# Window attention with a depthwise convolution: head 5's score products in a block of their own, bias added in three operations a half

## What was changed

Of the 24 products of a half, the 20 of heads 2, 0, 1, 3 and 4 stand in one block without a wait inside and signal `s_done`. Head 5's four products move to a function of their own, `last_head`, which signals `s_done` again: for the first half between the two projections, for the second behind the transposes of the fourth pair. `half_scored` is now raised by the last product of heads 2, 0 and 1. VectorE adds the bias in three operations of two heads each, where there were two of three heads: heads 0 and 1, heads 3 and 4, then heads 2 and 5. In the first half the third one comes behind the first residual; in the second it follows at once.

```diff
@@ -404,23 +404,29 @@
                 g = gidx(n, r)
                 if h == 0:
 
-                    pe.wait_ge(biased, upto(4, g - 1, 4))
+                    pe.wait_ge(biased, upto(6, g - 1, 6))
                 else:
 
-                    pe.wait_ge(biased, upto(4, g, 2))
+                    pe.wait_ge(biased, upto(6, g, 3))
                 w0, w1, w2, w3 = [(pair, w) for pair in (2 * h, 2 * h + 1) for w in range(2)]
-                for at, hd in ((w0, 2), (w0, 0), (w0, 1), (w1, 2), (w1, 0), (w1, 1), (w2, 2), (w2, 0), (w3, 2),
-                               (w2, 1), (w3, 0), (w3, 1)):
-                    last = score(r, *at, hd)
-                    if at == w3 and hd == 2:
+                for at in (w0, w1, w2, w3):
+                    for hd in (2, 0, 1):
+                        last = score(r, *at, hd)
+                    if at == w3:
                         last.then_inc(half_scored, 1)
-                for at in (w0, w1):
+                for at in (w0, w1, w2, w3):
                     score(r, *at, 3)
-                    score(r, *at, 4)
+                    last = score(r, *at, 4)
+                last.then_inc(s_done, 1)
+
+            def last_head(n, r, h):
+
+                g = gidx(n, r)
 
                 pe.wait_ge(half_scored, 2 * g + h + 1)
-                for at, hd in ((w0, 5), (w2, 3), (w1, 5), (w2, 4), (w2, 5), (w3, 3), (w3, 5), (w3, 4)):
-                    last = score(r, *at, hd)
+                for pair in (2 * h, 2 * h + 1):
+                    for w in range(2):
+                        last = score(r, pair, w, 5)
                 last.then_inc(s_done, 1)
 
             def transpose_probs(n, r, pair):
@@ -532,6 +538,9 @@
                     scores(*s, 0)
                 if live(*p):
                     project(*p, 0)
+                if live(*s):
+                    last_head(*s, 0)
+                if live(*p):
                     project(*p, 1)
                 if live(*b):
                     qk(*b, 0)
@@ -556,6 +565,8 @@
                     scores(*s, 1)
                 if live(*o):
                     transpose_probs(*o, 3)
+                if live(*s):
+                    last_head(*s, 1)
                 if live(*b):
                     values(*b, 0)
                 if live(*o):
@@ -640,7 +651,7 @@
                 act.wait_ge(qk_done, upto(3, g, j + 1))
                 if j == 0:
 
-                    act.wait_ge(s_done, upto(2, g - 2, 2))
+                    act.wait_ge(s_done, upto(4, g - 2, 4))
                 if j == 0:
                     A(wt(qm[:, r % 2, :]), win50(psR[:, place(n, r, j), 0:WIN * WN]), ACT.Identity, scale=SCALE,
                       bias=bq[:, 0:1]).then_inc(qk_out, 1)
@@ -954,25 +965,32 @@
                     v_.bn_stats(st1[:, 1, r, :], xtail(n, r, 0, 128)).then_inc(x_stats, 1)
                 v_.bn_stats(st1[:, 0, r, :], xmain(n, r)).then_inc(x_stats, 1 if r < STRIPS // 2 else 2)
 
-            def add_bias(n, r, h):
-
-                g = gidx(n, r)
-
-                dve.wait_ge(s_done, upto(2, g, h + 1))
+            def add_bias(n, r, h, last):
+
+                g = gidx(n, r)
+
+                dve.wait_ge(s_done, upto(4, g, 2 * h + last + 1))
                 if g == 0:
                     dve.wait_ge(bias_table, 1)
                 row = int(r == STRIPS - 1)
                 table = BM[:, row, 0:1, :].to_broadcast([128, 2, HEADS * L]) if h == 0 else BM[:, row, :, :]
-                for h0, h1, c0 in ((0, 3, 2 * h * L), (3, 6, (4 + 2 * h) * L)):
-                    out, tab = (v[:, :, h0 * L:h1 * L].rearrange("p a (s j) -> p a s j", j=L)
-                                for v in (sT[:, h, :, :], table))
-                    src = psS[:, 0:h1 - h0, c0:c0 + 2 * L].rearrange("p s (a j) -> p a s j", a=2)
-                    v_.tensor_tensor(out, src, tab, ALU.add).then_inc(biased, 1)
+                def heads(v, first, stride):
+                    return v.rearrange("p a (s j) -> p a s j", j=L)[:, :, first::stride, :][:, :, 0:2, :]
+
+                def add(first, stride, src):
+                    v_.tensor_tensor(heads(sT[:, h, :, :], first, stride), src.rearrange("p s (a j) -> p a s j", a=2),
+                                     heads(table, first, stride), ALU.add).then_inc(biased, 1)
+
+                if last:
+                    add(2, 3, psS[:, 2, 0:8 * L].rearrange("p (s c) -> p s c", s=2)[:, :, 2 * h * L:(2 * h + 2) * L])
+                else:
+                    add(0, 1, psS[:, 0:2, 2 * h * L:(2 * h + 2) * L])
+                    add(3, 1, psS[:, 0:2, (4 + 2 * h) * L:(6 + 2 * h) * L])
 
             def maxima(n, r, h):
                 g = gidx(n, r)
 
-                dve.wait_ge(biased, upto(4, g, 2 * h + 2))
+                dve.wait_ge(biased, upto(6, g, 3 * h + 3))
                 v_.reduce_max(mx[:, h, :], sT[:, h, :, :].rearrange("p a (s j) -> p (a s) j", j=L),
                               AX.X).then_inc(maxed, 1)
 
@@ -1168,9 +1186,11 @@
                 if (n, r) == (-1, STRIPS - 1):
                     setup_projection()
                 if live(*s):
-                    add_bias(*s, 0)
+                    add_bias(*s, 0, False)
                 if live(*p):
                     residual(*p, 0)
+                if live(*s):
+                    add_bias(*s, 0, True)
                 if closes(*p1):
                     norm_var(1, p1[0])
                 if closes(*a1):
@@ -1196,7 +1216,8 @@
                 if streamed(*c, MAIN_DRAIN):
                     convolve(*c, c[1] % 2 * 4 + 2)
                 if live(*s):
-                    add_bias(*s, 1)
+                    add_bias(*s, 1, False)
+                    add_bias(*s, 1, True)
                 if closes(*a1):
                     norm_var(0, a1[0])
                 if live(*s):
```

## The program it belongs to

```python
xw = windows(roll(groupnorm(x), (-3, -3)))          # 64 windows of 49 tokens
q, k, v = split(xw @ qkv_w + qkv_b);  q = q * 32 ** -0.5
attn = softmax(einsum('bwihd,bwjhd->bwhij', q, k) + bias[head] + mask[window])
x = x + roll(unwindow(einsum('bwhij,bwjhd->bwihd', attn, v) @ proj_w + proj_b), (3, 3))
x = x + depthwise3x3(groupnorm(x), w) + b
```

## Baseline

| what | value |
|---|---|
| median of 3 runs | 1107.09 us (1105.6 to 1109.51) |
| profiled execution, span of its slowest core, which is its time | 1108.5 us (cores: 1101.9 to 1108.5) |
| TensorE matmul / VectorE / ScalarE / GpSimd busy | 87% / 84% / 75% / 69% |
| chain of work that ended last, by engine | TensorE 27%, GpSimd 27%, VectorE 21%, issue 13%, ScalarE 8% |
| granted TensorE clock of the slowest core | 0.949 |

### One profiled run, no edit

The page is one execution under the profiler, slowest core; times in us unless marked ns, Lnnn a source line. Parts: engine busy times, 40 slices in busy tenths (PEclk is TensorE's granted clock), DMA queues, the critical chain, the costliest instruction groups (busy, mean ns, idle before and its releaser), DMA issues.

```text
span 1108.5 us, 30559 instructions; the slowest of 8 cores (1101.9 to 1108.5 us)
## 1 busy us (share of the span) xinstructions
PE 967.1 (87%) x12624; PEld 747.2 (67%) x12624; DVE 927.2 (84%) x1656; ACT 830.1 (75%) x1788; POOL 770.0 (69%) x594
## 2 busy tenths in 40 slices
PE   2699999889999999999989999898989899888673
PEld 1477777677767777777767777676777667666442
DVE  3356668889998999889998999889999887877797
ACT  1577776888868887888878897888878887787542
POOL 1344444788758885788858886788758887687755
PEclk9999999999989999899989999899989999899667
DMA  7400002000030003000030002100000000000001
GB/s 200 114 1 2 3 2 89 16 25 25 11 109 25 24 25 103 23 22 13 25 109 25 25 16 96 38 10 24 25 23 25 16 25 26 7 24 25 24 35 75
DMA packets 13243, 42.40 MB, mean 38 GB/s; under 512 B 1840, under 2 KB 6576, under 8 KB 12208
## 3 DMA queue, kind: packets, MB, share of 16 engines
q1 hardware_dynamic: 11936, 39.00, 10.8%
q10 hardware_dynamic: 1168, 1.45, 0.5%
HBM read 20.71 MB, written 19.73 MB: 36 GB/s over the span
## 4 chain that ended last, share of the span: by engine, by line
PE 27%; POOL 27%; DVE 21%; issue 13%; ACT 8%; DMA 2%; ACTq 0%; POOLq 0%; SPq 0%; DVEq 0%
POOL yt L871 15%; PE psR L380 11%; DVE ym L1158 9%; POOL sT L835 8%; PE psO L380 6%; PE psO L453 4%; PE psT L436 3%; PE psS L400 3%; POOL P L843 3%; DVE mx L976 2%; ACT prod L731 2%; DVE sm L985 2%; DVE sT L970 2%; ACT V L665 2%; ACT P L673 1%
## 5 line engine op out<-in xcount | busy, mean ns | idle before, releaser
L871 POOL TENSOR_TENSOR yt<-yt,prod 128x448 f32<-128x448 f32 (+1 forms) x240 | 329.6, 1374 | 25.0 <-ACT prod L731 6.3
L1158 DVE SCALAR_TENSOR_TENSOR ym<-x1m,weff,ym 128x784 f32<-128x784 f32 (+1 forms) x248 | 343.5, 1386 | 3.8
L835 POOL TENSOR_TENSOR sT<-sT,mx 128x588 f32<-128x588 f32 x128 | 190.3, 1486 | 86.7 <-DVE mx L976 86.7
L843 POOL TENSOR_TENSOR P<-P,rc 128x588 f32<-128x588 f32 x128 | 174.3, 1362 | 84.8 <-DVE rc L994 80.7
L380 PE MATMUL psR<-xn,wm 128*128 128x400 f32 x384 | 177.1, 543 | 38.5 <-issue 29.4
L453 PE MATMUL psO<-PT,V 128*64 128x49 f32 x3072 | 166.9, 233 | 34.1 <-ACT PT L684 28.4
L453 PEld LDWEIGHTS psO<-PT,V 128*64 128x64 f32 x3072 | 139.1, 139 | 71.2 <-ACT PT L684 31.8
L665 ACT ACTIVATE V<-psR 64x192 f32<-64x192 f32 x512 | 165.4, 323 | 16.0 <-PE psR L380 5.3
L673 ACT ACTIVATE P<-sT 128x588 f32<-128x588 f32 x128 | 90.5, 707 | 89.6 <-POOL sT L835 88.8
L436 PE MATMUL psT<-ident,P 128*128 128x128 f32 x768 | 140.1, 292 | 6.5 <-ACT PT L684 4.0
L985 DVE TENSOR_REDUCE sm<-P 128x12 f32<-128x588 f32 x128 | 97.8, 764 | 55.8 <-ACT P L673 55.7
(11 more groups left out here) (109 smaller groups left out, 1804.9 us busy)
## 6 DMA issues: line engine op xcount, KB each, us to landing
Xm<-in_x SPq DMA_DIRECT2D x7, 1568.0 KB, 9.5
out<-ym SPq DMA_DIRECT2D x24, 392.0 KB, 2.4
Xt<-in_x SPq DMA_DIRECT2D x16, 392.0 KB, 11.2
out<-yt SPq DMA_DIRECT2D x23, 224.0 KB, 2.0
out<-ym SPq DMA_DIRECT2D x7, 420.0 KB, 2.8
Xm<-in_x SPq DMA_DIRECT2D x2, 784.0 KB, 11.8
out<-yt SPq DMA_DIRECT2D x7, 140.0 KB, 1.8
out<-Xm SPq DMA_DIRECT2D x2, 224.0 KB, 3.0
```

What stands on the lines that cost most here:

```text
L835: TT(v, v, per_head(mx[:, h, :]), ALU.subtract).then_inc(centred, 1)
L843: TT(v, v, per_head(rc[:, h, :]), ALU.mult).then_inc(probs, 1)
L871: TT(acc, acc, product(q, i), ALU.add).then_inc(conv_p, 1)
L1158: v_.scalar_tensor_tensor(out=y, in0=v, scalar=weff[:, 0, tap:tap + 1], in1=y, op0=ALU.mult, op1=ALU.add).then_inc(conv_m, 1)
```

## Forecast, written ahead of the run

TensorE and VectorE were both taken as nearly full. TensorE's 17 us and VectorE's 10 us over 64 strips, overlapping and partly hidden in idle, were taken as 10 us: 1117 us, 8 in 10 between 1103 and 1129.

## On the chip

Faster: a run takes 0.75% less time than it did.

The changed kernel took 1099.24 us, the median of 5 runs (1096.75 to 1102.48), against 1107.09 us for the kernel before (5 runs, 1105.6 to 1109.51): a ratio of 0.9925, 95% interval 0.9905 to 0.9945. It became faster by about 8 us. The slowest core of the profiled execution spans 1097.5 us, and the mean granted TensorE clock of the cores lies between 0.963 and 0.970 where it was between 0.949 and 0.957 before.

The account below looks back on a forecast made before the run.

Parts of the forecast that it names:

- The added work that it named: Head 5's products running alone on TensorE, 17 us over 64 strips, and a third VectorE bias operation per half, 10 us.
- TensorE is 92.5% and VectorE 93.5% busy, neither has much slack, so added work adds time: Steady stretch: both engines get more to do; part hides in the 7% idle, 10 us remain.
- The first block shrinks by 0.19 us a half: TensorE's block of 24 products, 0.80 us: its inner wait moves behind the projection, saving about 0.19 us.
- Head 5's products alone cost 0.32 us, a net 0.26 us a strip: TensorE: head 5's four products lose array sharing with heads 3 and 4; net 0.13 us per half, 17 us over 64 strips.
- The VectorE operations cost 0.16 us a strip: VectorE's third bias operation: about 0.03 us right behind two, 0.13 apart behind the residual; 10 us in all.
- The earlier start of four heads buys little: Products of 526.06 are picked up only at 527.82, since VectorE is busy with other work; no size given.
- The way to the other side: Head 5's products overlap the projection's start; half of 0.19 us per half on the path: 12 us, 1095 us; faster 0.15.

## Looking back

### Why the prediction was wrong

The prediction was slower by 10 us, 1117 us (1103 to 1129); the kernel became faster by 8, to 1099.24 us, outside the range and on the other side. The added work that it named does cost time where TensorE is the limit. Two gains that it did not have in its sum are larger.

**The cause of the outcome.** The kernel gains in two places that stand apart. Strips of an image are numbered 0 to 7, and a strip's time runs from the first maxima of the strip before it to its own.

1. *TensorE's clock at an image's end.* In strip 3 TensorE waits 2.6 us for VectorE's and ScalarE's work on the norm of the image that has ended, and before the change its clock then ran at 1.2 GHz for 7 to 10 us in 33 of 40 such strips. In image 2 on core 0 the strip took 19.55 us, and after the change 17.51 with the clock at 2.4 GHz; in all, the time at the lower clock fell from 104.8 to 73.7 us a core. TensorE's part of the change alone, with head 5's products apart and the bias still added in two operations, gives most of this gain (5.7 of 6.7 us over five images) and a ratio of 0.9955. That the clock is what costs is shown by the kernel before with twelve matmuls without use in the waiting gap: 1096.14 us, ratio 0.9888, with nothing else changed. That more work for TensorE is enough, without the regrouping, is shown by four extra products a half in the kernel before, which bring the time at the lower clock to 74.4 us; they take up part of the wait (1.51 us are left of 2.59; 2.24 after the change). Chance has a share: in 6 of the 40 strips the clock did not fall behind the same wait even before the change, and one small VectorE copy a strip, which adds nothing to TensorE, brought the time at the lower clock to 92.7 us in its profile.
2. *GpSimd and VectorE in each other's way.* In strip 5 of each image GpSimd's subtraction of the maxima took 1.93 us beside a convolution tap on VectorE of 1.97; after the change the same two, starting at the same offsets, took 1.17 and 1.22, and the strip fell from 16.50 to 15.36 us, 5.6 us over five images. VectorE's part alone, with TensorE's products in their old block, gives this, and a ratio of 0.9954; with its three operations put together ahead of the residual, so that only the order is undone, the gain is gone and the ratio is 1.0048. Why this order spares the pair, where all starts are the same to 0.01 us, stays open.

Over 63 intervals from strip to strip, as means of the cores, the costs are 4.9 us in the first ten and 6.0 in strips 1 and 2 of images 2 to 6. The gains are 6.7 and 5.6 us at the two places above, 2.5 in image 1, 5.4 in the last eight intervals and 0.3 elsewhere; the costs of 10.9 less the gains of 20.5 give 9.6, the sum's 9.5 up to rounding. In the last eight intervals the lower clock falls from 15 to 4 us, but its share of their gain wasn't measured apart. The 6.0 us are for the most part the same two effects the other way: strip 1 jumped from 15.2 to 16.0 us in 28 of 40 cases (such a jump, looked at with the small copy, came with GpSimd operations of 2.05 and 1.74 us instead of 1.13 and 1.14), and strip 2 from 15.5 to 17.3, with the clock at 1.2 GHz for a part, in 11 of 40.

**Point by point.**

- *TensorE is 92.5% and VectorE 93.5% busy, neither has much slack, so added work adds time: this is the step that failed.* The shares were right, but the sum priced only lengths of instructions at a fixed speed and had no term for a change of speed. Durations on three engines moved: the clock for TensorE (104.8 to 73.7 us at 1.2 GHz), the neighbour for GpSimd and VectorE (1.93 to 1.17 and 1.97 to 1.22 us). And in strips 6 and 0 of an image neither engine's added time shows: 0.56 us more on TensorE and an operation more on VectorE cost 0.06 to 0.07 us there; in strip 6 of image 2 on core 0 TensorE was busy for 13.80 us of 15.25, and 14.65 of 15.30 after.
- *The first block shrinks by 0.19 us a half.* Right in kind: from 0.80 us to 0.57 where the transposes follow at once, and to a median of 0.69 where the projection does. The eight records of heads 3 and 4 that the prediction counts as eight products are four, two records each; its times do not hang on that.
- *Head 5's products alone cost 0.32 us, a net 0.26 us a strip.* Too small. From their start to the next matmul they take 0.31 us, but a lone group added to the kernel before costs 0.51 us. In strips that TensorE bounds the change costs 0.56 us (13.35 to 13.91), about twice the forecast. In that strip (strip 4 of image 0, core 0) the difference stands in the matmuls ahead of and behind the lone group, which take 0.20 us more together; with 0.23 saved in the block and 0.31 for the group that makes 0.28 a half. The sum left this out.
- *The VectorE operations cost 0.16 us a strip.* Too large. Three operations of 343 ns take the place of two of 443, 0.14 us more a half, and 16.1 us more in all on VectorE (118.6 against 102.5); with VectorE's part alone the strips 0 and 7 grow by 0.06 us. Its 4.0 us in strips 1 and 2 are jumps of 0.7 us and more in some strips, and come with a small copy in place of the third operation too (2.9 us).
- *The earlier start of four heads buys little.* Not contradicted; no run moved it by itself.
- *The way to the other side was that TensorE keeps the 0.19 us of the shorter block.* Its time, 1095 us, was near the outcome by luck: its mechanism was not at work, as TensorE has more to do, not less, and the time came from elsewhere.

### What to carry to other kernels

Before pricing an added microsecond, look at what speed the busy engine runs at: in a stretch where the granted clock lies under 1.00, a TensorE that is a little busier can be faster, and twelve matmuls without use in a gap of 2.6 us gave 1.1% here, more than the change itself (0.75%). Compare the mean duration of one operation from strip to strip, too: where GpSimd's 588-element operation takes 1.17 us in one strip and 1.93 in another, the order of VectorE's work is worth trying, as a sum of fixed durations did not foretell the result here. When a change has two parts, run each alone: here both gained 0.45%, in different places.

### What the runs showed of the hardware that was not expected

- A TensorE gap of 2.6 us was followed by 6.8 to 10.2 us at 1.2 GHz in 33 of 40 strips before the change, and by none in 6. Twelve matmuls in the gap kept 2.4 GHz through all 40, and the time at the lower clock fell from 104.8 to 45.7 us a core in all.
- Four products of 32 rows by 49 columns that stand alone between matmuls of the full array cost 0.51 us, of which 0.31 pass from their start to the next matmul; within the block of 24 the whole took 0.80.
- The same GpSimd operation beside the same VectorE operations, with equal starts, took 1.17 or 1.93 us. In strip 5 of images 2 to 6 it was 1.93 on all cores before the change, and 1.17 on all cores after; in strip 1 one kernel showed both a faster and a slower course, 15.3 and 16.0 us.
